# 8-column heads on the two row halves of TensorE, with seven rotating banks

**Trace summary.** How to read it: one execution, slowest core, us unless ns; L and a number is a source line. 1 busy time by engine, 2 the same in 40 slices (tenths; PEclk the granted TensorE clock), 3 DMA queues, 4 the chain that set the end, 5 groups by cost and what they waited for, 6 DMA issues and landing times. The chain is left out here.

```text
span 2482.9 us, 31666 instructions
## 1 busy us (share of the span) xinstructions
PE 1950.1 (79%) x8554; PEld 960.9 (39%) x8554; DVE 1794.4 (72%) x3275; ACT 1009.8 (41%) x1957; POOL 882.1 (36%) x835
## 2 busy tenths in 40 slices
PE   4988988898464996759996884896865888848997
PEld 2433433343252443522223432342641233236775
DVE  4788888886555773278873485784266999969998
ACT  1333433343232663016772101564035666524553
POOL 3566766665111231120000013232001666633443
PEclk8999999999586997579998897998586898858998
DMA  2000000000006450153330006452002000020000
GB/s 84 3 5 5 5 2 5 5 5 1 26 1 159 73 94 13 53 151 62 62 49 10 0 1 167 75 88 33 4 16 51 1 0 0 0 86 1 0 0 18
DMA packets 108078, 87.77 MB, mean 35 GB/s; under 512 B 21446, under 2 KB 102508, under 8 KB 107340
## 3 DMA queue, kind: packets, MB, share of 16 engines
q1 hardware_dynamic: 107404, 86.41, 15.9%
q10 hardware_dynamic: 576, 0.20, 0.0%
HBM read 47.32 MB, written 19.92 MB: 27 GB/s over the span
## 5 line engine op out<-in xcount | busy, mean ns | idle before, releaser
L503 PE MATMUL bank<-stg_kM_st,stg_q_st 128*128 128x512 bf16 (+3 forms) x768 | 255.9, 343 | 67.2 <-PEq L265 55.2
L2182 ACT ACTIVATE l0a_core_probs<-bank 128x512 f32<-128x512 f32 x256 | 152.1, 598 | 324.6 <-PE bank L2095 318.8
L521 PE MATMUL bank<-stg_q_st,stg_kE_st 128*128 128x512 bf16 (+3 forms) x768 | 243.9, 334 | 18.8 <-ACT l1f_core_probs L584 4.9
L1497 POOL TENSOR_TENSOR l3scan_hc<-l3scan_state,l3scan_c_sb 128x512 f32<-128x512 f32 x128 | 162.1, 1269 | 82.1 <-DVE l3scan_state L1479 72.8
L555 DVE TENSOR_REDUCE l1f_core_rowmax<-bank 128x1 f32<-128x512 f32 x256 | 158.7, 680 | 35.8 <-PE bank L503 35.3
L2022 DVE TENSOR_REDUCE l0a_core_rowmax<-bank 128x1 f32<-128x512 f32 x256 | 168.9, 665 | 18.6 <-PE bank L2002 17.1
L1437 PE MATMUL bank<-l3scan_hc,ident 128*128 128x512 f32 x256 | 153.0, 689 | 30.1 <-DVE l3m_zs L1489 21.0
L584 ACT ACTIVATE l1f_core_probs<-bank 128x512 f32<-128x512 f32 x256 | 139.2, 598 | 80.0 <-PE bank L521 80.0
L2212 POOL TENSOR_TENSOR l0a_core_total<-l0a_core_total,l0a_core_probs 128x1024 f32<-128x1024 f32 x64 | 155.0, 2422 | 8.6 <-ACT l0a_core_probs L2182 1.6
L2002 PE MATMUL bank<-l0a_core_k_hi,l0a_core_q_split 128*128 128x512 f32 x256 | 149.8, 594 | 8.2 <-DVE l0a_core_rowmax L2022 5.1
L1479 DVE TENSOR_TENSOR_SCAN l3scan_state<-l3scan_decay,bank 128x512 f32<-128x512 f32 x128 | 153.9, 1208 | 1.5 <-ACT l3scan_decay L1459 1.5
(11 more groups left out here) (509 smaller groups left out, 4538.5 us busy)
## 6 DMA issues: line engine op xcount, KB each, us to landing
l3g_w<-in_l3f_w SPq DMA_DIRECT2D x18, 256.0 KB, 5.6
stg_v_st<-l1a_v_v_pad SPq DMA_DIRECT2D x16, 256.0 KB, 5.1
stg_v_st<-l1f_v_v_pad SPq DMA_DIRECT2D x16, 256.0 KB, 5.0
stg_v_st<-l2a_v_v_pad SPq DMA_DIRECT2D x16, 256.0 KB, 4.9
stg_q_st<-l1a_q_scr SPq DMA_DIRECT2D x16, 192.0 KB, 3.4
stg_kM_st<-l1a_k_scr SPq DMA_DIRECT2D x16, 192.0 KB, 4.3
stg_kE_st<-l1a_k_scr SPq DMA_DIRECT2D x16, 192.0 KB, 4.9
stg_q_st<-l1f_q_scr SPq DMA_DIRECT2D x16, 192.0 KB, 3.5
```

Source lines behind the costliest of these rows:

```text
L503: mm = nc.tensor.matmul(out[:, 0:keys_to(qt)], q_st[g][:, h, qt * P:(qt + 1) * P], kM_st[g][:, h, 0:keys_to(qt)], start=True, stop=not causal)
L521: nc.tensor.matmul(e_bank[s % E_BANKS][:, q_from(kt):SEQ], kE_st[g][:, h, kt * P:(kt + 1) * P], q_st[g][:, h, q_from(kt):SEQ], start=True, ...
L1497: nc.gpsimd.tensor_tensor(hc[n % HC_RING][:, :], state[n % RING][:, :], c_sb[n % RING][:, :], ALU.mult).then_inc(hc_done, 1)
L2182: nc.scalar.activation(probs[p % 2][:, kt, h, :], e_bank[(p + s + (s >= SUM_AT)) % 2][:, :], ACT.Exp, scale=scale).then_inc(exp_done, 1)
```

**Old kernel.**

| stretch, us from the start | what | PE busy | DVE busy | ACT busy | granted PE clock |
|---|---|---|---|---|---|
| 806.8 to 980 (173.2) | l1a core and the start of its tail | 146.35 | 114.73 | 106.82 | 0.95 |
| 1120 to 1340 (220) | l1f core | 194.82 | 153.26 | 145.63 | 0.96 |
| 1520 to 1700 (180) | l2a core | 147.88 | 139.43 | 100.83 | 0.94 |

**Task.**

```python
logits = jnp.einsum('bhqd,bhkd->bhqk', q, k) * scale       # 4 x 16 heads, 512 x 512, 8 columns deep
mask = jnp.tril(jnp.ones((T, T), dtype=x.dtype))           # l1a and l2a only
logits = logits + (1.0 - mask)[None, None, :, :] * big_neg
attn = jax.nn.softmax(logits, axis=-1)
out = jnp.einsum('bhqk,bhkd->bhqd', attn, v)
...
return jnp.einsum('btd,de->bte', out, w_out) + b_out
```

**Change tried.** A head's 48 rows are no longer padded: heads 0 and 1 of a unit lie on partitions 0 to 47, heads 2 and 3 on 64 to 111, the maxima at rows 48, 49 and 112, 113, and the -1 rows are in one k tile that serves both products. Successive products alternate between the halves. Zeroing of tiles, the second k tile and the staged copy of v go; v is read where it was made. Scores have banks 3 to 6, maxima and their turning share banks 0 to 2, the v-products have bank 7. The maxima run one and a half units ahead, in pairs after pairs of score products, and go through the queries in falling order. The mask product goes; in the causal stages VectorE adds the mask in the instruction that takes the maximum, which writes its sum back to the bank. Four DMAs write the maxima of a unit. Four fp32 products into bank 7, whose results nobody reads, stand behind the fill. The loops are unrolled, and GpSimd's small add ahead of each mask (L597) goes.

```diff
+    for r in range(2):
+        heads, rows = slice(GROUP * g + 2 * r, GROUP * g + 2 * r + 2), slice(HALF_ROWS * r, HALF_ROWS * r + TERM_ROWS)
+        eng.dma_start(q_st[g][rows, :, :], q_rows[:, heads, tokens]).then_inc(staged[g], 16)
+        eng.dma_start(k_st[g][rows, :, :], k_rows[:, heads, tokens]).then_inc(staged[g], 16)
...
+    AHEAD = STEPS + STEPS // 2
+        every, maxima, scores = (0, 1, 2, 3, 4, 5, 6), (0, 1, 2), (3, 4, 5, 6)
...
+    def turns_at(n):
+        i, s = divmod(n + AHEAD - 2, STEPS)
+        return i - 1 if s == 0 and i <= UNITS else 0
...
-        mm = nc.tensor.matmul(out[:, 0:keys_to(qt)], q_st[g][:, h, qt * P:(qt + 1) * P], kM_st[g][:, h, 0:keys_to(qt)],
-                              start=True, stop=not causal)
-        if causal:
-            mm = nc.tensor.matmul(out[:, qt * P:(qt + 1) * P], identb[:, :], mask[:, :], start=False, stop=True)
+        nc.tensor.matmul(bank_of["m", n][:, 0:keys_to(qt)], q_st[g][half(r), j, qt * P:(qt + 1) * P], k_st[g][half(r), j, 0:keys_to(qt)],
+                         start=True, stop=True).then_inc(m_ready, 1)
...
+        nc.tensor.matmul(bank_of["e", n][:, q_from(kt):SEQ], k_st[g][with_max(r), j, kt * P:(kt + 1) * P],
+                         q_st[g][with_max(r), j, q_from(kt):SEQ], start=True, stop=True).then_inc(e_ready, 1)
...
+    def pe_keep_busy(pe):
+        for _ in range(4):
+            nc.tensor.matmul(o_bank[:, :], env.ident[:, :], env.xT[:, 0:SEQ], start=True, stop=True)
...
+        if causal:
+            nc.vector.tensor_tensor_reduce(out=src, in0=src, in1=mask[:, SEQ - keys_to(qt):SEQ], scale=1.0,
+                                           scalar=-3.0e38, op0=ALU.add, op1=ALU.max, accum_out=out).then_inc(max_done, 1)
+        else:
+            nc.vector.tensor_reduce(out, src, AX.X, ALU.max).then_inc(max_done, 1)
...
         for j in range(M_PARTS):
+            for r in range(2):
+                row = q_st[g][HALF_ROWS * r + MAX_ROW + j:HALF_ROWS * r + MAX_ROW + j + 1, :, :].rearrange("p h (t q) -> p (h t) q", q=P)
+                sp.dma_start(row, m_part[i % 2][2 * TPS * r:2 * TPS * (r + 1), j, :]).then_inc(m_rows[g], 16)
...
+            pe_keep_busy(pe)
+            for n in range(0, M_LAST, 2):
+                i, s, kt = e_step(n)[0:3]
+                for k in range(2):
+                    pe_e(pe, n + k)
+                if turns_at(n):
+                    pe_t(pe, turns_at(n))
+                for k in range(2):
+                    if n + k + AHEAD < M_LAST:
+                        pe_m(pe, n + k + AHEAD)
+                if s == GROUP - 2 and i:
+                    pe_v(pe, i - 1, TPS - 1)
+                if s % GROUP == GROUP - 2 and kt:
+                    pe_v(pe, i, kt - 1)
```

More of the change, by code:

```diff
@@ L31 @@
 TERM_ROWS = len(Q_TERMS) * DH
-MAX_ROW = 64
+HALF_ROWS = 64
+MAX_ROW = TERM_ROWS
 M_PARTS = 2
@@ L225, in all_sent, with load_group, attention8_prep @@
         eng.wait_ge(sem, 16 * len(TERM_RUNS[0]) * len(range(i, units, len(sent))))
[L228 to L239, removed]
+def load_group(eng, b, g, qk_scr, staging, staged):
+    q_st, k_st = staging
+    tokens = slice(b * SEQ, (b + 1) * SEQ)
+    q_rows, k_rows = (scr.rearrange("j (d h) t -> (j d) h t", h=HEADS) for scr in qk_scr)
+    for r in range(2):
+        heads, rows = slice(GROUP * g + 2 * r, GROUP * g + 2 * r + 2), slice(HALF_ROWS * r, HALF_ROWS * r + TERM_ROWS)
+        eng.dma_start(q_st[g][rows, :, :], q_rows[:, heads, tokens]).then_inc(staged[g], 16)
+        eng.dma_start(k_st[g][rows, :, :], k_rows[:, heads, tokens]).then_inc(staged[g], 16)
+def attention8_prep(env, st, cfg, qk_scr, v_pad, staging, staged, part, sent, mask):
     nc, tag = env.nc, cfg["tag"]
@@ L244, in attention8_prep @@
     weights = dict(cfg["weights"])
-    if consts:
+    if mask is not None:
         weights["mask"] = "causal_mask"
@@ L361, in low @@
                         nc.vector.tensor_copy(dst.rearrange("p t h d -> p (t h) d"), src.rearrange("p t h d -> p (t h) d")).then_inc(v_kept, 1)
[L363 to L366, removed]
+            if mask is not None:
+                nc.vector.memset(mask[:, 0:SEQ - P], 0.0)
+                nc.vector.tensor_copy(mask[:, SEQ - P:SEQ], w["mask"][:, :])
             for u in range(len(units) + 2):
@@ L425, in stage_zeros @@
     nc = env.nc
[L426 to L430, removed]
+    q_st, k_st = ([st.sb(f"{n}{s}", [P, 2, SEQ], BF16) for s in range(SLOTS)] for n in ("q_st", "k_st"))
     with nc.Block() as block:
@@ L433, in _, with attention8_core @@
         def _(dve):
[L434 to L448, removed]
+            for tile in k_st:
+                for r in range(2):
+                    nc.vector.memset(tile[HALF_ROWS * r + 32:HALF_ROWS * (r + 1), :, :], -1.0)
+    return q_st, k_st
+def attention8_core(env, st, cfg, qk_scr, v_pad, o_raw, staging, staged, sent, mask):
     nc, causal = env.nc, cfg["causal"]
     scale = 1.0 / math.sqrt(DH)
-    q_st, kM_st, kE_st, v_st = staging
+    q_st, k_st = staging
     STEPS = GROUP * TPS
[L460 to L463, removed]
+    UNITS = BATCH * GROUPS
+    AHEAD = STEPS + STEPS // 2
+    o_bank = env.bank[7]
     probs = st.sb("probs", [P, TPS, GROUP, SEQ])
@@ L509, in pe_t @@
[L509 to L517, removed]
-        if s == 0:
[L519 to L522, removed]
@@ L524, in pe_v, with half, with_max, m_step @@
-    def pe_v(pe, b, g, kt):
-        i = GROUPS * b + g
+    def half(r):
+        return slice(HALF_ROWS * r, HALF_ROWS * r + TERM_ROWS)
+    def with_max(r):
+        return slice(HALF_ROWS * r, HALF_ROWS * r + TERM_ROWS + M_PARTS)
+    def m_step(n):
+        i, s = divmod(n, STEPS)
+        qt, j, r = TPS - 1 - s // GROUP, s % GROUP // 2, s % 2
+        return i, s, qt, j, r, 2 * TPS * r + TPS * j + qt
+    def e_step(n):
+        i, s = divmod(n, STEPS)
+        kt, j, r = s // GROUP, s % GROUP // 2, s % 2
+        return i, s, kt, j, r, 2 * r + j
@@ new lines, in attention8_core, with give_banks, give @@
+    M_LAST = STEPS * UNITS
+    bank_of, before = {}, {}
+    def give_banks():
+        held = {}
+        def give(key, banks, n):
+            bank = banks[n % len(banks)]
+            bank_of[key], before[key] = env.bank[bank], held.get(bank)
+            held[bank] = key
+        every, maxima, scores = (0, 1, 2, 3, 4, 5, 6), (0, 1, 2), (3, 4, 5, 6)
+        for n in range(STEPS):
+            give(("m", n), every, n)
+        give(("t", 0), every, STEPS)
+        for n in range(STEPS, AHEAD):
+            give(("m", n), every, n + 1)
+        used = 0
+        for n in range(0, M_LAST, 2):
+            for k in range(2):
+                give(("e", n + k), scores, n + k)
+            if turns_at(n):
+                give(("t", turns_at(n)), maxima, used)
+                used += 1
+            for k in range(2):
+                if n + k + AHEAD < M_LAST:
+                    give(("m", n + k + AHEAD), maxima, used)
+                    used += 1
@@ new lines, in turns_at, with wait_bank, pe_m @@
+    def turns_at(n):
+        i, s = divmod(n + AHEAD - 2, STEPS)
+        return i - 1 if s == 0 and i <= UNITS else 0
+    def wait_bank(pe, key):
+        if before[key] is None:
+            return
+        kind, n = before[key]
+        if kind == "m":
+            pe.wait_ge(max_done, n + 1)
+        elif kind == "t":
+            pe.wait_ge(m_split, n + 1)
+        else:
+            pe.wait_ge(exp_done, n + 1)
+    def pe_m(pe, n):
+        i, s, qt, j, r, _ = m_step(n)
+        g = i % GROUPS
+        if s == 0:
+            pe.wait_ge(staged[g], 64 * (i // GROUPS + 1))
+        wait_bank(pe, ("m", n))
+        nc.tensor.matmul(bank_of["m", n][:, 0:keys_to(qt)], q_st[g][half(r), j, qt * P:(qt + 1) * P], k_st[g][half(r), j, 0:keys_to(qt)],
+                         start=True, stop=True).then_inc(m_ready, 1)
@@ new lines, in pe_t, with pe_e @@
+    def pe_t(pe, i):
+        pe.wait_ge(max_done, STEPS * (i + 1))
+        wait_bank(pe, ("t", i))
+        nc.tensor.transpose(bank_of["t", i][0:STEPS, 0:P], rowmax[i % 2][:, :], env.ident[:, :]).then_inc(turned, 1)
+    def pe_e(pe, n):
+        i, s, kt, j, r, _ = e_step(n)
+        g = i % GROUPS
+        if s == 0:
+            pe.wait_ge(m_rows[g], 32 * M_PARTS * (i // GROUPS + 1))
+        wait_bank(pe, ("e", n))
+        nc.tensor.matmul(bank_of["e", n][:, q_from(kt):SEQ], k_st[g][with_max(r), j, kt * P:(kt + 1) * P],
+                         q_st[g][with_max(r), j, q_from(kt):SEQ], start=True, stop=True).then_inc(e_ready, 1)
@@ L526, in pe_v @@
+    def pe_v(pe, i, kt):
+        b, g = divmod(i, GROUPS)
         if causal:
@@ L528, in pe_v @@
         else:
-            pe.wait_ge(exp_done, EXP0 + STEPS * i + GROUP * (kt + 1))
-        if kt == 0:
-            pe.wait_ge(o_kept, i + KEPT0)
+            pe.wait_ge(exp_done, STEPS * i + GROUP * (kt + 1))
+        if kt == 0 and i:
+            pe.wait_ge(o_kept, i)
         for h in range(GROUP):
```

(152 more changed lines are left out.)

24 lines of the change are left out of this document (1 added, 23 removed).

**Predicted.** VectorE was to set the pace once TensorE's products overlap. l1f gains 15 to 20 us, each causal stage ends 8 us better to 7 us worse, zeroing and loads give 8 us: 27 us off, near 2456 us, range 2425 to 2498 us.

**After the run.** The edit cost 3.2% of the run time.

The changed kernel takes 2561.50 us, the median of four runs from 2556.98 to 2562.78, beside 2481.94 us for the kernel before. The ratio is 1.0315, with a 95% interval of 1.0299 to 1.0332. The forecast was 2456 us.

What follows compares the result with a forecast made beforehand.

Steps and rivals of the forecast that it cites:

- The clock: Core stages: no term of the sum slows TensorE; only the rival has the granted clock fall, from 0.95 to one half.
- Each causal stage: l1a and l2a: some 20 us less idle time against late DMAs and mask sum; 8 us better to 7 us worse.
- the strongest way to the other side: Cores: half-filled, overlapped products halve the clock, l1f loses some 35 us, kernel about 2535 us; slower had chance 0.20.
- l1f: Stage l1f: VectorE sets the pace, 11.6 us a unit, 0.9 us less; 15 to 20 us gained with loop ends.
- The overlap of row halves: TensorE in the core stages: two products on opposite row halves cost about what one does.
- The stall that was forecast: l1f, each unit: VectorE stalls 0.8 us, as the maxima's four DMA issues and landing must fit in 3.7 us.
- The late maxima: Causal stages: maxima turned only six steps (3.7 us) ahead of the first score product; late DMAs cost some 12 us.
- The mask on VectorE: Causal stages: sum with the mask costs 0 to 60 ns more than a plain maximum, 256 times, up to 15 us.
- Zeroing and smaller loads: Whole kernel: less zeroing and smaller loads give back about 8 us once.

**Why the prediction was wrong.**

**Main cause.** The causal stages run at half of TensorE's clock, and the half-row form of their score and maxima products (48 to 50 of the 128 rows, alternating between the halves) is what brings it down. From 830 us on, the granted clock of l1a is 0.50 to 0.54 after the change and was 1.00 before, and each stage takes 50 us more (203.3 us against 153.7 us in l1a). With full, zero-padded rows put back alone, the clock was 0.99 and the kernel took 2519.1 us in place of 2561.5 us. The second cause is that the maxima run, and are turned, too short a way ahead of the scores. With them four steps earlier and nothing else changed, the kernel took 2529.9 us, and with both it took 2453.6 us, less than the 2481.9 us of the kernel before.

**The clock (the step that failed).** The prediction summed everything at the clock of before: its sum has no term for a slower clock, and it gives no reason for that. Each causal stage was to end between 8 us better and 7 us worse, and took 50 us more. The fall to one half was kept as the strongest way to the other side, with 2535 us, and a slower kernel had a chance of one in five. That rival named the right cause in part, half-filled products, but laid the fall to TensorE's having less work, and how long TensorE is busy turned out not to be the measure. With the mask product put back between half-row products, TensorE was busy for all of a 60 us window and had 0.50; with full rows it was busy for 46.35 us and had 0.99. The Trainium skill, "TensorE: Matmul & The Clock Gate", Part 1, says that the clock gate opens by how busy TensorE has lately been; the first of these two windows disagrees if busy is read as the profile's busy time, and the measurement decides. The rival also had its price in the wrong place: it put 35 us of loss on l1f, where the clock stayed at 1.00 and 9 us were won. At the full clock and with the maxima earlier, the causal stages took 143.9 and 144.5 us, 9 to 10 us less than before, so without the fall of the clock the forecast for them would have erred only a little, and upwards.

**The overlap of row halves (right).** It was forecast that two half-row products cost about what one does. In l1f the next two started 0.22 us after two of 512 columns, and one product over all 128 rows had taken as long in the kernel before. The Trainium skill, same page, Part 3 on packing small matmuls, says that products on different row groups run at the same time, and the trace agrees.

**l1f (direction right, size off).** Forecast were 15 to 20 us less, measured were 9 us (188.7 us against 198.0 us), and 12.14 us a unit in place of the 11.6 us forecast. VectorE was to set the pace, with 9.9 us of maxima, 0.9 us for turning and splitting and 0.8 us of stall a unit. The maxima took that, but it still waited 34.3 us for TensorE's products over the stage (35.8 us before). In one unit (1208.64 to 1220.77 us) it idled 1.7 us and spent some 0.5 us on splitting. The stall that was forecast is hardly there as such: the weight loads waited 17.1 us for the maxima's DMA over 15 units, but TensorE's products stood still for only 3.3 us of it. With the maxima four steps earlier l1f took 179.2 us, 19 us less than before, and with full rows but late maxima 195.7 us.

**The late maxima (direction right, size off, the way only in part shown).** The forecast let six steps and 3.7 us stand against four issues and a landing. The 3.7 us are six maxima at VectorE's own pace; by the forecast unit of 11.6 us, six steps are 4.4 us. In l1a of the changed kernel one unit's turning began at 886.38 us and its scores at 892.47 us. The cost was put at some 12 us a stage; at half rows the earlier maxima saved 15.7 and 15.8 us in the causal stages, and at full rows 32.5 and 34.0 us (176.4 less 143.9, 178.5 less 144.5). TensorE's products stood still for the maxima's DMA for 3.0 us in l1a at half rows and for 17.8 us at full rows. So the wait is larger at the full clock, but neither figure is the whole saving. The v-products' wait for ScalarE's copy fell as well, from 11.3 to 1.5 us at half rows, and the same edit shifts which widths of score and maxima products meet; what each of these gave is not separated.

**The mask on VectorE (size right, not paid).** Forecast were 0 to 60 ns more for each maximum and up to 15 us a stage; measured were about 50 ns of VectorE's time (0.52 against 0.47 us from one maximum of 384 keys to the next), or 13 us over 256 maxima. Its place changed nothing that the kernel's time shows: 2453.6 us against 2456.6 us at full rows and with early maxima. At half rows the mask product on TensorE cost 116 us more (2677.2 less 2561.5), since TensorE was already the slow engine.

**Zeroing and smaller loads (size near, source not borne out).** Forecast were about 8 us given back once. Outside the three stages (from the first to the last exponential of each) the changed kernel takes 1965.0 us, 13 us less than the 1977.7 us before. But with zeroing and the second k tile put back, along with the full rows, that part still took 1965.9 us, so nearly all of the gain has another source. A shorter fill is the likely one: there are fewer maxima ahead of the first score product, and with four more of them that part took 1969.9 us at half rows and 1979.0 us at full rows. This was not tried by itself.

**What the four added products did.** Four fp32 products whose results nobody reads stand ahead of the first score product of each stage. In l1a the clock was 0.50 when they began, 0.91 over their last 2 us and 1.00 for the next microseconds, then 0.50 again. So a full clock at the start did not last here. The kernel without them was not tried.

**What stays open.** Half-row products one after the other, on one half, were not tried, so it isn't shown how much of the fall is due to few rows and how much to the overlap that shortens them. With the mask product put back between them, the maxima products no longer overlapped and the clock was still 0.50, but the score products overlapped on. Why l1f keeps the clock and the causal stages don't is only argued: its fp32 v-products, with 128 rows, take four times 1.06 us of a 12.14 us unit, and in the causal stages they get narrower with the mask.

**What to carry to other kernels.**

Padding with zeros to 128 rows can be what holds TensorE's clock; after small products have been packed on parts of the rows, read the granted clock by stage before anything else. Take the clock apart from busy time: a stage at 100% busy and 0.50 is slow for another reason than one at 77% and 0.99. And when one value goes through turning, splitting and DMAs before its use, count the issues one by one, and price the steps of lead at the pace of the whole unit: four steps more of lead gave 32 to 66 us here, though not by the DMA's wait alone.

**What the runs showed of the hardware that was not expected.**

- The granted clock did not follow TensorE's busy time: 60.00 of 60 us busy at 0.50 with half-row score and maxima products, 46.35 of 60 us busy at 0.99 with full-row ones, though most of the added rows were zeros. The full-row products also did not overlap, so rows and overlap changed together.
- The clock was gained and lost again within one stage. With full-row products of the same width added ahead of each pair of maxima products, it was 0.50 in one stretch of 25 us and 0.93 in the next, under the same kinds of products.
- A slower clock hid part of the late maxima: TensorE's products stood still for them for 3.0 us in l1a with half rows and for 17.8 us with full ones, and running them four steps earlier was worth 31.6 us and 65.5 us.
- A weight load that waits for a DMA need not hold the products up: the loads waited 15.4 us in l1a, the products 3.0 us.
- The instruction that adds and takes the maximum has a read-out of 138 ns behind it, which overlaps the next one; together they cost about 50 ns more per maximum than the plain one, where the means of the main instructions differ by 30 ns.
